# First-stage loads, index columns and one-hot order in a two-layer graph network kernel

## The edit

The whole `src` index table is no longer loaded in the first stage; only its first 64 columns (16 groups) are, early. In its place GpSimd issues the load of dst's rows for the marks once seven chunks of P are copied. The `dst` columns, the next-destination columns and the rest of the index table are loaded once Q's twelfth chunk is copied, on SyncE's queue ahead of the wait for the Q stores. VectorE forms three one-hots, then the columns `relc` and `relL`, then the memset. In the loop, one-hots are three groups ahead instead of two. In the first stage VectorE takes chunk k+2's moments before it copies chunk k-2's projection.

```diff
-HOT = 2
+HOT = 3
@@
-    def marks_sync(sp, m, base_b):
+    def marks_rows(eng, m):
         dI, pI, cont, lowm, relb = m
         rows = dst[0:EP].rearrange("(p e) -> p e", p=MP)
-        sp.dma_start(dI[0:MP, 1:MG * GE + 1], dst[1:EP + 1].rearrange("(p e) -> p e", p=MP)).then_inc(dst_loaded, 16)
-        sp.dma_start(dI[0:MP, 0:1], rows[:, 0:1], allow_slow_non_contiguous=True).then_inc(prev_loaded, 16)
+        eng.dma_start(dI[0:MP, 1:MG * GE + 1], dst[1:EP + 1].rearrange("(p e) -> p e", p=MP)).then_inc(dst_loaded, 16)
+        eng.dma_start(dI[0:MP, 0:1], rows[:, 0:1], allow_slow_non_contiguous=True).then_inc(prev_loaded, 16)
+
+    def marks_sync(sp, m, base_b):
+        marks_rows(sp, m)
@@ first stage, SyncE
                     sp.dma_start(win[:, :], row(first)).then_inc(win_loaded, 16)
+                    sp.dma_start(idx0[:, 0:TURN * GT], src_cols[:, 0:TURN * GT]).then_inc(idx_loaded, 16)
                     for k in range(NCH):
                         if k + FIRST < NCH:
                             load(k + FIRST)
-                        if k + FIRST == NCH:
-                            sp.dma_start(idx0[:, :], src_cols).then_inc(idx_loaded, 16)
@@ first stage, GpSimd
+                    pool.wait_ge(p_copied, NCH // 2)
+                    marks_rows(pool, marks_memory(work[:, :]))
@@ first stage, VectorE
                         scale(k)
+                        if k + 2 < NCH:
+                            moments(k + 2)
                         if k >= 2:
                             copy(k - 2)
-                        if k + 2 < NCH:
-                            moments(k + 2)
@@ edge block, SyncE
-                            marks_sync(sp, m, base_b)
+                            sp.dma_start(base_b[:, :], first.partition_broadcast(P)).then_inc(base_loaded, 16)
                             sp.dma_start(ends[:, :], row(last)).then_inc(lasts_loaded, 16)
                             marks_sync_store(sp, m)
-                            marks_sync_cols(sp, m)
@@
                         if opening:
+                            sp.wait_ge(q_copied, NCH - 2)
+                            marks_sync_cols(sp, m)
+                            sp.dma_start(idx0[:, TURN * GT:ET], src_cols[:, TURN * GT:ET]).then_inc(idx_loaded, 16)
                             for u in range(2):
                                 sp.wait_ge(q_stored[u], 16 * (NCH // 2))
@@ edge block, VectorE
                             marks_vector(dve, m)
-                            marks_vector_places(dve, m, base_b, relc[:, :])
-                            marks_vector_lasts(dve, m, relc[:, :], relL)
-                            dve.wait_ge(marks_stored, 32)
-
                             dve.wait_ge(lasts_loaded, 16)
@@
                         for s in range(HOT):
                             onehot(0, s)
+                        if opening:
+                            marks_vector_places(dve, m, base_b, relc[:, :])
+                            marks_vector_lasts(dve, m, relc[:, :], relL)
+                            dve.wait_ge(marks_stored, 32)
+                            dve.wait_ge(idx_loaded, 32)
                         dve.wait_ge(consts_loaded, 48)
```

## What the kernel has to compute

```python
h = jnp.maximum(_layernorm(x, axis=-1), 0.0)
msg_in = jnp.concatenate([h[src], h[dst], w[:, None]], axis=1)
msg = jax.nn.relu(msg_in @ W1 + b1) @ W2 + b2
agg = jax.ops.segment_max(msg, dst, num_segments=n)        # 0 for nodes without edges
x = x + jax.nn.relu(jnp.concatenate([h, agg], axis=1) @ U1 + c1) @ U2 + c2
h = jnp.maximum(_layernorm(x, axis=-1), 0.0)
proj = jnp.einsum('ni,rio->nro', h, (w_comp @ weight.reshape(B, I * O)).reshape(R, I, O))
x = x + jax.nn.relu(h @ root_weight + jax.ops.segment_sum(proj[src, rel_type], dst, n) + bias)
```

## The kernel as it stood

| | before |
|---|---|
| median of 3 runs | 9729.13 us (9728.93 to 9740.96) |
| profiled execution, its own time | 9767.94 us |
| its span | 9766.1 us |
| busy: PE, DVE, ACT, POOL | 63%, 41%, 9%, 62% |
| mean granted TensorE clock | 0.748 |
| first stage | from 0 to about 82 us of the span |
| opening of the edge block | from there to the first group's scan at 163.43 us |

### Profiler output for the unedited kernel

How to read it: one execution, slowest core, us unless ns; L and a number is a source line. 1 busy time by engine, 2 the same in 40 slices (tenths; PEclk the granted TensorE clock), 3 DMA queues, 4 the chain that set the end, 5 groups by cost and what they waited for, 6 DMA issues and landing times. The chain is left out here.

```text
span 9766.1 us, 99090 instructions
## 1 busy us (share of the span) xinstructions
PE 6163.0 (63%) x23786; PEld 4066.3 (42%) x23786; DVE 3995.9 (41%) x7371; ACT 907.3 (9%) x1485; POOL 6052.3 (62%) x6297
## 2 busy tenths in 40 slices
PE   5777777777777777777774555455554455544555
PEld 4444544444454454444443333333333333333333
DVE  4444444444444444444452333333333333333333
ACT  3111111111111111111130000000000000000001
POOL 4666666666666666666645666666666666666664
PEclk8877777877777777787786677766777777777777
DMA  5222222222222222222231111111111111111112
GB/s 161 80 79 81 80 79 80 80 81 79 80 80 81 79 79 80 80 80 79 80 91 42 46 45 45 45 45 44 45 45 46 45 44 45 46 45 45 44 45 60
DMA packets 461074, 644.78 MB, mean 66 GB/s; under 512 B 156850, under 2 KB 284026, under 8 KB 460516
## 3 DMA queue, kind: packets, MB, share of 16 engines
q0 software_dynamic: 200704, 411.44, 15.3%
q1 hardware_dynamic: 247540, 226.22, 7.9%
q10 hardware_dynamic: 12768, 6.42, 0.2%
HBM read 615.44 MB, written 28.13 MB: 66 GB/s over the span
## 5 line engine op out<-in xcount | busy, mean ns | idle before, releaser
L552 POOL DMA_INDIRECT G<-p_tab,idxs x3136 | 3056.3, 975 | 1805.5 <-issue 877.8
L1060 POOL DMA_INDIRECT hT<-h_tab,idxs x3136 | 2966.0, 946 | 1651.6 <-issue 923.3
L1101 PE MATMUL psA<-S,hT 128*128 128x256 f32 x3136 | 1203.6, 515 | 2070.5 <-issue 1506.4
L1101 PEld LDWEIGHTS psA<-S,hT 128*128 128x128 f32 x3136 | 785.7, 257 | 2473.9 <-issue 1739.2
L671 DVE TENSOR_TENSOR_SCAN R<-mk,R,psM 128x512 f32<-128x512 bf16 x784 | 999.2, 1274 | 1210.8 <-remote 699.5
L587 PE MATMUL psM<-Z,w 128*128 128x512 f32 x1568 | 1073.0, 773 | 517.7 <-ACT Z L640 476.6
L599 PE MATMUL psE<-E,O 128*128 128x64 f32 x6272 | 1015.7, 317 | 494.7 <-DVE E L682 314.4
L599 PEld LDWEIGHTS psE<-E,O 128*128 128x128 f32 x6272 | 965.6, 235 | 565.9 <-DVE E L682 362.7
L1216 DVE TENSOR_TENSOR aggT<-psV,aggT 128x64 f32 x768 | 171.6, 224 | 2389.3 <-issue 2052.2
L583 PE MATMUL psZ<-oh,Qw 65*128 65x512 f32 x1568 | 968.5, 702 | 31.1 <-issue 19.3
L640 ACT ACTIVATE Z<-psZ,b1c 128x512 f32<-128x512 f32 x784 | 522.1, 686 | 4313.9 <-remote 3129.3
(11 more groups left out here) (89 smaller groups left out, 3414.5 us busy)
## 6 DMA issues: line engine op xcount, KB each, us to landing
mk<-marks SPq DMA_DIRECT2D x392, 256.0 KB
G<-p_tab,idxs POOLq DMA_INDIRECT x3136
pl<-marks SPq DMA_DIRECT2D x392, 128.0 KB
hT<-h_tab,idxs POOLq DMA_INDIRECT x3136
Qw<-q_tab SPq DMA_DIRECT2D x784, 32.0 KB
xa<-in_x SPq DMA_DIRECT2D x28, 448.0 KB, 6.7
p_tab<-pr SPq DMA_DIRECT2D x14, 448.0 KB, 3.2
oh<-in_w SPq DMA_DIRECT2D x392, 4.0 KB
```

The costliest lines, as they stand in the source:

```text
L552: pool.indirect_dma_start(G[:, r, j, :], None, p_tab, bass.IndirectOffsetOnAxis(ap=idxs[:, s, j:j + 1], axis=0)).then_inc(gathered[r], 16)
L1060: pool.indirect_dma_start(G[:, s, j, :], None, h2_tab, bass.IndirectOffsetOnAxis(ap=idxs[:, s, j:j + 1], axis=0)).then_inc(l1_gathered[q], 16)
L1101: ins = nc.tensor.matmul(psA[:, b, u * NB * W:(u + 1) * NB * W], G[:, 2 * q + u, j, :], S[q // 2 % 2][:, q % 2, u * GT + j, :, :].rearrang ...
```

## Measured

New time over old: 1.0029, so close to no change.

The changed kernel takes 9770.76 us (median of 34 runs, 9715.53 to 9791.06), the kernel before 9735.6 us (34 runs, 9700.98 to 9762.86). The ratio is 1.0029, with a 95% interval of 1.0019 to 1.0040: slower by 28 us, 18 to 39 (the two medians lie 35.2 us apart). Single runs of one kernel differ by up to 76 us, more than the change is worth, so one span says little: the profiled execution of the changed kernel (9760.64 us, span 9758.8) is even shorter than that of before. Its first 200 us are what repeats, and there the two traces differ.

The account below looks back on a forecast made before the run. Two long, hardly touched edge loops were taken to set the time; 9729 us, less 10 for the first stage, plus 16 for the opening block, a little less if columns hurt Q stores less, gave 9733 us, range 9716 to 9749.

Parts of the forecast that it names:

- First stage: Stage before the edge block: VectorE's moments ahead of the projection copy close most of ScalarE's 13.1 us idle; 10 us off.
- One-hots three ahead leave the loop as it is: Two long edge loops: TensorE idles only 31.1 us over 1568 matmuls before the one-hot's matmul, so the loops stay unchanged.
- where 4 were forecast: Opening of the edge block: the third one-hot needs the second pair's places, issued 5 us after the first's; 4 us more.
- Column work between one-hots and memset: Opening of the edge block: 11.3 us of column work, which ran in the wait for Q, now lies on the path.
- The 2 us that the forecast took back: Opening of the edge block: 2 us off the 18 us for a third group already summed, leaving 16 us.
- The late columns hold back the last Q store as the early ones did: End of the Q chain: 4.7 MB of columns take 20 us as before; window loads leave at about 64.5 us into the block.
- the twelfth copy stands at about 38 us into the block: Q chain in the edge block's opening: 2.4 us a copy and some 6 us for the marks' store put the twelfth there.
- the sum had +3: Block's start to first window load: the load leaves at about 64.5 us into the block instead of 61.4, 3 us later.
- in case the columns hurt the Q stores less: Q stores in the edge block's opening: a little off the sum if columns delay them less, giving 9733 us.

## Looking back

### Why the prediction was wrong

The main cause of the measured 28 us is that the opening of the edge block begins its first scan 26.5 us later (189.94 us of the span against 163.43), and of this the largest term was not in the forecast: a second long wait, 23.64 us, in the chain that computes, copies and stores Q in 14 chunks. It falls to 0.51 us when GpSimd's gathers are held back.

- **First stage, forecast 10 us off: right.** Taking the moments ahead of the copy closed ScalarE's waits (13.1 us to 0.3), and the block starts 10.85 us earlier. The exchange of loads made in the same stage was not run by itself.
- **One-hots three ahead leave the loop as it is: right.** With that alone put into the kernel before, it took 9728.55 us against 9739.06 (ratio 0.9997, 0.9979 to 1.0016); that leaves no room for the whole loss in the loop, though for some of it. The one-hots cost 4.6 us once, for the places of the second pair, where 4 were forecast.
- **Column work between one-hots and memset, forecast 11.3 us: right.** With that work put back ahead of the one-hots the first scan came 11.0 us earlier. From the first window load to the first scan the path grew by 15.79 us, where this and the 4 us of the one-hots make 15.3. The 2 us that the forecast took back, because a third group is already summed, are not there at the first scan: they show at the second, 1.56 us behind the first against 3.54 before, and are gone at the third.
- **The late columns hold back the last Q store as the early ones did: right in kind, forecast too long.** The wait was 13.92 us. The forecast had the twelfth copy 38 us into the block and the first window load at 64.5, which is 26.5 us; it took 154.76 - 133.46 = 21.3 us. This error of 5.2 us works against the next one.
- **"After, at 2.4 us a copy and some 6 us for the marks' store, the twelfth copy stands at about 38 us into the block": this step failed.** It stood at 133.46 - 71.76 = 61.7 us, 23.7 us late, the length of a single wait. The step took the Q chain's one long wait in the trace of before as the columns' and concluded that without columns in the way the copies would run at 2.4 us each. But with the columns gone from there, the gathers of P's rows that GpSimd issues at the same time held the chain up for 23.64 us, while the DMA engines were 17% busy and, from 103 us on, no packet of Q was under way. With the gathers held back until Q's twelfth chunk, the wait was 0.51 us, the first window load went out 23.9 us earlier (130.9 us against 154.8), and the kernel took 9720.26 us against 9728.66 of before, ratio 0.9988 (0.9967 to 1.0009), instead of 1.0029.

So moving the columns did not remove a wait: theirs came back at the end of the chain, 13.92 us, and one of 23.64 us, made by the gathers, stood where it had been. From the block's start to the first window load that is +21.57 us, where the sum had +3. In the kernel before the gathers cost far less: with them held back there, the waits beside the columns were 16.8 us against 18.4, and the last copy came 5.2 us earlier. The likely reason is that both waits ran at the same time there, but that is argued and not shown. In the trace of before, TensorE's signal for the eighth chunk came at 106.45 us, at the end of its matmuls as drawn, so that copy waited for its store alone, and from 123.42 us on, beside VectorE's work on the columns, the gathers came more slowly (3.75 us for one instead of 0.95). And loading the columns early again, with everything else changed, did not bring back one wait of 17.7 us: the copies waited 22.84 us and then 11.38 and 2.72 us. The first window load then stood at 143.4 us, 11.4 us earlier than in the changed kernel.

That late columns starve a Q store is seen in the queues of the changed kernel from 138 to 148 us (packets, MB, share):

```profile
q1 hardware_dynamic: 348, 3.93, 95.2%
q10 hardware_dynamic: 347, 0.18, 5.9%
```

SyncE's queue (q1) moved 11 KB a packet, ScalarE's (q10) 512 bytes: in those 10 us the engines served as many packets of ScalarE's as of SyncE's and moved some twenty times less for it. The Trainium skill, "DMA: Bandwidth & Descriptors", section "Queues, rings and completion order", says that each engine takes turns between queues by the packet. If its packets are those that the profile counts, 348 against 347 agrees with that.

The predicted 9733 us (range 9716 to 9749) lies 37.8 us under the measured 9770.76. Of these, 20.5 us are the opening, forecast 6 us later (16 - 10) and found 26.5 us later: 23.7 us by the step above and 2.5 us after the first window load, less 5.2 us for the shorter columns' load and 0.85 us in the first stage, and 0.4 us of rounding. A further 2 us were taken off the sum in case the columns hurt the Q stores less; and 6.5 us are the base, the median of three runs, 9729.13 us, where 34 runs gave 9735.6. The rest, some 9 us, is within what the interval of the ratio leaves open, and no run here assigns it.

What stays open is how the gathers hold up the chain. In the trace's records of semaphores the counter of finished Q matmuls rises for the eighth chunk at 123.57 us, 20 ns before the copy starts, though that chunk's matmuls are drawn as ended at 97.8 us. So the copy waited for TensorE's signal, not for a store. The seventh chunk's signal was already 3.6 us behind its matmuls (99.01 us against 95.4). Whether the matmuls ran late or only their signal was late, the runs don't tell. In each of the four traces with early gathers and late columns the wait ends 3.8 to 5.3 us after the 32nd gather, the last of the unbroken stream, is issued.

### What to carry to other kernels

A wait that ends on a busy queue may have a second cause beside it: before a transfer is moved out of the way, ask what else is running in that stretch, and don't take the chain's undisturbed pace from the part of the trace ahead of it. One run with the transfer gone, or with the other work held back, tells. Work that fills a wait costs nothing; moved behind the event that ends the wait, it costs its full length, here 11.3 us of work, 11.0 us by the run that moved it back. For an effect of 0.3% compare a mark in the trace that repeats (the first scan repeated within 0.5 us), since whole spans of one kernel here differ by 0.8%.

### What the runs showed of the hardware

- In these runs a long unbroken stream of gathers, one every 1.25 us with the DMA engines 17% busy, held up other engines. Where it lay over the Q chain, a copy waited 23.6 to 25.7 us, and 0.51 us with the gathers held back; where it lay over SyncE's window loads, two issues took 9.16 and two more 10.54 us, against 1.81. Small loads of constants, moved away, did not change it (24.31 us). Early in the stream nothing was late: it runs from 82.62 us on, and TensorE's signals at 85.07 and 86.82 us came within 0.2 us of their matmuls' ends.
- A gather issued during VectorE's work on the marks took 4.33 us instead of 0.94:

```profile
73.41 4.33 POOL L558 DMA_INDIRECT G<-p_tab,idxs  x1 [1.45 <-DVE idxs L659]
...
85.11 0.94 POOL L558 DMA_INDIRECT G<-p_tab,idxs  x1 [0.30 <-issue]
```

The Trainium skill, "SBUF — State Buffer", section "Who interferes with whom", describes VectorE and GpSimd as blocking each other on a shared port; the two lengths agree with it.
- Runs of the changed kernel with a higher mean granted clock were slower, not faster: the four fastest (9715.53 to 9725.29 us) had 0.735 to 0.740, the four slowest (9779.75 to 9791.06 us) 0.746 to 0.750. No run here tells why.
